# The second chunk's upper rows of the first group are loaded through ScalarE's queue

## The edit

In the second chunk of the first group, the eight loads of the upper rows are issued by ScalarE, and the second bf16 part of the last item (the second batch's last q chunk) is made by ScalarE after these loads instead of ahead of them. GpSimd issues the first chunk's upper rows alone, and then makes its remaining third parts.

```diff
+    def second_part(n):
+        which, cols = columns(n)
+        nc.scalar.wait_ge(rest1, n + 1)
+        nc.scalar.activation(parts[:, which, 1, cols], rest[:, n % 2, :], ACT.Copy).then_inc(part2, 1)
+
+    def last_part():
+        second_part(len(items) - 1)
...
     @block.scalar
     def _(act):
-        for what, n in plan:
+        for what, n in plan[:-1]:
             which, cols = columns(n)
             if what == "rest":
-                act.wait_ge(rest1, n + 1)
-                nc.scalar.activation(parts[:, which, 1, cols], rest[:, n % 2, :], ACT.Copy).then_inc(part2, 1)
+                second_part(n)
                 continue
...
         pool.wait_ge(m["q_filled"], 1)
-        for c in range(NCH):
-            pool.wait_ge(first_stored[c], FIRST_STORED)
-            load_half(pool, 0, 1, upper_in[c], slice(c, c + 1))
-            if c == 0:
-                projected["thirds_left"]()
+        pool.wait_ge(first_stored[0], FIRST_STORED)
+        load_half(pool, 0, 1, upper_in[0], slice(0, 1))
+        projected["thirds_left"]()
...
+        act.wait_ge(first_stored[1], FIRST_STORED)
+        load_half(act, 0, 1, upper_in[1], slice(1, 2))
+        projected["last_part"]()
         for s in range(-LEAD, END):
```

More of the change, by code:

```diff
@@ L500, in thirds_left @@
             third(n)
-    return dict(parts=parts, made=(part1, part2, part3), rest1=rest1, thirds_left=thirds_left, v_copied=v_copied, q2=w["q2"], k2=w["k2"], v2=w["v2"],
+    return dict(parts=parts, made=(part1, part2, part3), rest1=rest1, thirds_left=thirds_left, last_part=last_part, v_copied=v_copied, q2=w["q2"], k2=w["k2"], v2=w["v2"],
                 ready2=w["ready2"], rest=rest, terms=terms, qk=qk)
```

## The program it belongs to

```python
q = query @ wq + query @ Aq @ Bq * LORA_SCALE
k = query @ wk
v = query @ wv + query @ Av @ Bv * LORA_SCALE
q, k, v = (split(q), split(k), split(v))          # 16 heads of 8
q, k = apply_rope(q, sin, cos), apply_rope(k, sin, cos)
scores = jnp.einsum('bhqd,bhkd->bhqk', q, k) / jnp.sqrt(jnp.float32(dh))
scores = jnp.where(causal, -1e9, scores)
out = jnp.einsum('bhqk,bhkd->bhqd', jax.nn.softmax(scores, axis=-1), v)
```

## Where the time went without the edit

| what | value |
| --- | --- |
| median of 3 runs | 812.3 us (809.77 to 813.0) |
| the profiled execution: its time, its span | 813.53 us, 811.7 us |
| busy PE (TensorE) | 678.9 us (84%) |
| busy DVE (VectorE) | 621.2 us (77%) |
| busy ACT (ScalarE) | 491.8 us (61%) |
| busy POOL (GpSimd) | 249.4 us (31%) |
| granted TensorE clock, 40.0 to 48.7 us, 48.7 to 53.1, 53.1 to 74.3 | 0.50, 0.50, 0.50 |

### Its profile

How to read it: one execution, slowest core, us unless ns; L and a number is a source line. 1 busy time by engine, 2 the same in 40 slices (tenths; PEclk the granted TensorE clock), 3 DMA queues, 4 the chain that set the end, 5 groups by cost and what they waited for, 6 DMA issues and landing times. The chain is left out here.

```text
span 811.7 us, 15441 instructions
## 1 busy us (share of the span) xinstructions
PE 678.9 (84%) x5342; PEld 256.6 (32%) x5343; DVE 621.2 (77%) x1516; ACT 491.8 (61%) x660; POOL 249.4 (31%) x529
## 2 busy tenths in 40 slices
PE   5636979988779888898999999999999999641994
PEld 3311222233233322232322222222222221530884
DVE  6878878888856879998799999999999960430564
ACT  1502766766658646666877777777777789300541
POOL 5631233224574422236400000000000000255586
PEclk9955999999989999999999999999999999855998
DMA  5342721211202022220022202010000000513120
GB/s 129 108 115 70 203 75 36 60 29 35 60 1 79 4 59 60 61 60 2 2 79 60 60 2 56 6 48 14 1 2 1 2 3 1 176 58 121 53 85 23
DMA packets 35833, 42.59 MB, mean 52 GB/s; under 512 B 8808, under 2 KB 25753, under 8 KB 35761
## 3 DMA queue, kind: packets, MB, share of 16 engines
q1 hardware_dynamic: 32848, 36.82, 16.8%
q0 software_dynamic: 2304, 3.75, 1.4%
q10 hardware_dynamic: 608, 1.07, 0.6%
HBM read 28.74 MB, written 12.93 MB: 51 GB/s over the span
## 5 line engine op out<-in xcount | busy, mean ns | idle before, releaser
L987 ACT ACTIVATE probs<-st 128x1024 f32<-128x1024 f32 x448 | 393.1, 930 | 129.6 <-PE st L845 127.1
L1101 DVE TENSOR_REDUCE maxima<-mx 128x1 f32<-128x512 f32 x624 | 394.3, 683 | 28.4 <-PE mx L828 25.6
L862 PE MATMUL po<-probs,vt 128*9 128x512 f32 (+3 forms) x1792 | 215.3, 552 | 5.4 <-POOL probs L719 5.0
L828 PE MATMUL mx<-km,qm 64*128 64x512 bf16 (+3 forms) x840 | 157.5, 366 | 42.7 <-DVE maxima L1101 29.4
L845 PE MATMUL st<-qm,km 64*128 64x512 bf16 (+3 forms) x896 | 160.3, 357 | 3.5 <-DMA qe<-mparts 2.0
L845 PE MATMUL st<-qe,ke 64*128 64x512 bf16 (+3 forms) x896 | 160.0, 357 | 0.0
L828 PEld LDWEIGHTS mx<-km,qm 64*128 64x128 bf16 x840 | 47.7, 93 | 244.6 <-issue 132.8
L1097 DVE CUSTOM_DVE_ANT_0 masked_scores<-mask,mx 128x256 bf16<-128x256 f32 (+3 forms) x216 | 96.4, 488 | 25.3 <-PE mx L828 24.3
L700 POOL TENSOR_TENSOR msplit<-negmax,zeros 128x16 bf16<-128x16 f32 x32 | 7.1, 221 | 274.1 <-DVE negmax L1106 274.1
L719 POOL TENSOR_SCALAR_AFFINE_SELECT probs<-probs 128x256 f32<-128x256 f32 x128 | 50.5, 408 | 94.6 <-ACT probs L987 94.3
L845 PEld LDWEIGHTS st<-qm,km 64*128 64x128 bf16 x896 | 45.6, 95 | 42.9 <-ACT probs L987 18.6
(11 more groups left out here) (186 smaller groups left out, 637.4 us busy)
## 6 DMA issues: line engine op xcount, KB each, us to landing
qm<-parts_q SPq DMA_DIRECT2D x60, 96.0 KB
km<-parts_k SPq DMA_DIRECT2D x60, 96.0 KB
w<-in_L_ffn_w SPq DMA_DIRECT2D x8, 512.0 KB, 7.9
qe<-mparts SPq DMA_DIRECT2D x192, 2.0 KB
slots<-no_token SPq DMA_DIRECT2D x1, 2955.5 KB, 15.8
moe_taken<-slots SPq DMA_DIRECT2D x23, 128.5 KB, 2.1
qm<-parts_q SPq DMA_DIRECT2D x30, 64.0 KB
km<-parts_k SPq DMA_DIRECT2D x30, 64.0 KB
```

The lines of the kernel that those rows point to most:

```text
L828: nc.tensor.matmul(bank(key)[:, 0:w], qm[rows, n % SLOTS, qb // QPC, pair, qb % QPC * P:qb % QPC * P + P], km[rows, n % SLOTS, pair, ck * ...
L862: mm = nc.tensor.matmul(po[VW * j:VW * j + VD, q0:CH], vt[:, b, kb, H // 2 * half + PAIRS * g + pair, :], probs[:, (2 * s + pair) % PROBS, ...
L987: nc.scalar.activation(probs[:, (2 * s + pair) % PROBS, :, 0:w], st[pair][:, :, 0:w], ACT.Exp).then_inc(exp_done, 1)
L1101: nc.vector.tensor_reduce(to, scores, X, ALU.max).then_inc(taken(key)[0], 1)
```

## A guess before measuring

VectorE's maxima were taken to pace the opening, where its wait for the second chunk's upper rows lies on the path to the end. Removing most of it gave 812.3 - 3.9 = 808.4 us, range 805.5 to 811.3.

## Timing with the edit

Faster: a run takes 0.75% less time than it did.

The changed kernel takes 806.75 us (median of 12 runs, 805.2 to 809.53), the kernel before 812.43 us (12 runs, 809.77 to 815.15). The ratio is 0.9925, with a 95% interval of 0.9908 to 0.9943: 6.1 us less, by the interval between 4.6 and 7.5. Run once more, the same changed kernel came to a ratio of 0.9951 (0.9933 to 0.9970), 4.0 us less; the experiments come back to the gap.

The account below looks back on a forecast made before the run.

Parts of the forecast that it names:

- The wait that goes: Opening of the attention: most of VectorE's 4.44 us wait for the second chunk's upper rows goes, gaining 3.9 us.
- the named step: In the opening, TensorE turns the first chunk's maxima before its next unit, so some 0.5 us of VectorE's wait stays.
- The start of the loads: ScalarE's eight loads begin near 40.8, when its first copy ends, and take 4.3 us to issue, until near 45.2.
- The landing: The second chunk's upper rows land 2.6 us after the issues end, near 47.8, before VectorE is ready at 48.71.
- The prediction's other case: Group 1's loads, issued meanwhile by SyncE, crowd the upper rows: they land near 49 and the gain is 3 us.
- No cost behind the last part: ScalarE's last part moves to about 45.8, GpSimd's last third to about 47; the split needs GpSimd at 48.71: no cost.
- The rest unaltered: Behind the opening, the rest of the kernel starts 3.9 us earlier and runs as before: 808.4 us.
- The way to slower: ScalarE issues slowly against SyncE's queue, last part and split come late, rows no sooner: 815 us; slower given 0.06.

## Afterwards

### Why the prediction was right in the main and where it missed

**The main cause.** The gain that the runs account for, some 3.9 us, is VectorE's idle time between the first and the second chunk's maxima, where it waited 4.44 us for the second chunk's upper rows. It went because these rows are issued earlier, ahead of most of group 1's loads, and not because they go through ScalarE. The table sets the opening, from the first chunk's negated maxima to the second's, beside the measured time; differences of the opening are against 21.5 us, the mean of two traces before, and the measured ones are the ratio's interval times 812.4 us.

| kernel | opening, us | difference | measured difference, us |
| --- | --- | --- | --- |
| before, two traces | 21.07, 21.97 | | |
| the change, two runs | 17.75, 17.45 | -3.9 | -4.6 to -7.5; -2.4 to -5.4 |
| GpSimd's loads ahead of its last thirds | 17.06 | -4.5 | -1.5 to -5.5 |
| ScalarE's loads at the old, late start | 24.77 | +3.3 | +0.7 to +4.7 |
| before, group 1's loads held | 18.10 | -3.4 | -1.0 to -4.4 |
| the change, group 1's loads held | 17.05 | -4.5 | -4.1 to -7.8 |

The difference of the opening has the measured sign every time and lies inside the interval five times of six. With the loads left on GpSimd's own queue and started early, the time is 0.9957 of the time before; with ScalarE's queue and the late start it is 1.0034, slower than before.

**The wait that goes (right, its size in part by luck).** The prediction put the gain at 3.9 us, by letting VectorE's idle 4.44 us go except for some 0.5 us in which TensorE turns the first chunk's maxima. VectorE's wait for the rows is 1.12 and 0.82 us in two traces of the changed kernel, 4.44 and 5.33 in two before: 3.9 us less on average. Against the one trace that the prediction was read from, the opening fell by 3.3 us. And what is left is not the turning but the rows, which still come late: the opening less VectorE's wait for them is 16.63 or 16.64 us in all four traces, so the turning cost VectorE nothing. It costs 0.4 us (an opening of 17.06, though VectorE waits for no rows) where the rows are in time, as with GpSimd's loads ahead of its last thirds; there the named step is the limit.

**The start of the loads (size off).** The eight loads were to begin when the first of ScalarE's last two second parts ended, 1.7 us behind SyncE's first lower row. They began 0.7 us behind it (38.31 against 37.64), before the activation ahead of them ran at 38.69. The eight issues took 4.8 us (38.31 to 43.07), where 4.3 was said.

**The landing (mis-sized).** The sum added 2.6 us, the landing of SyncE's stores, to the end of the last issue, though the profile counts it from the start of an issue (GpSimd's last issue began at 47.26 before, landed 5.2 us later, and TensorE's weight load follows at 52.50). It took 4.6 us from the end (43.07 to 47.65), or 5.1 from the start, which ate the earlier start: the rows were to be there 0.9 us before VectorE had done with the first chunk's maxima, and came 0.5 us after. The prediction's other case, rows crowded by group 1's loads and a gain of 3 us, is nearer to this trace. With group 1's loads held in the kernel before, GpSimd's last row landed in 2.2 us instead of 5.2. With them held in the changed kernel, the rows still took 4.3 us from the start of the last issue, so group 1's loads are a part of the delay, and the rest of it stays open. The Trainium skill, page "DMA: Bandwidth & Descriptors", section "Issuing engines are not separate DMA queues", says that transfers started by SyncE, ScalarE or GpSimd run on the same 16 DMA engines and interleave; GpSimd's landing of 5.2 us beside group 1's loads and of 2.2 us without them agrees. The same page's section "Issuing engine by pattern" says that the hardware path of SyncE and ScalarE is generally faster. Here the measurement went the other way, from the start of the last issue to the landing: 2.7 us for GpSimd and 5.1 us for ScalarE (42.52 to 47.65) with the early start, 5.2 us and 8.3 us with the late one. For these loads the measurement decides.

**No cost behind the last part (right).** ScalarE's last second part and GpSimd's last third, now behind the loads, were to cost nothing. They ran at 43.12 and until 44.98, and GpSimd's split of the first chunk's maxima waited until 47.35 for VectorE.

**"The rest unaltered" (too simple).** Behind the opening the kernel was to run as before, 3.9 us earlier. The first measured median fell by 5.7 us, against 3.9 forecast. Two runs of the same changed kernel gave ratios of 0.9925 and 0.9951, and their traces differ by 2.4 us between 199 and 278 us, at granted clocks of 0.94 and 1.00 against 0.91 and 0.95. The step that failed is that the rest repeats to the microsecond. Whether a small part of the excess belongs to the change stays open: 0.9951 agrees with the opening alone (3.9 of 812.4 us, 0.9952), the first interval doesn't quite. One sign points to the change: the median time less the opening is 789.2 to 790.6 us in four runs with the loads on ScalarE (the change twice, with group 1's loads held, with the late start), and 790.9 to 792.3 in three with them on GpSimd (before, the early start, group 1's loads held). So a microsecond or so may come from GpSimd being rid of the loads. Each opening is read from one or two traces, and no run tells this from scatter.

**The way to slower (not taken).** The prediction's case for a slower kernel was late rows and a late split. With ScalarE's loads put at the late start, late rows did make the kernel slower than before, by 0.7 to 4.7 us; the early start is what kept that away. The split came at 47.35 and 47.44 us in two traces of the changed kernel, right behind VectorE's maxima.

### What to carry to other kernels

Before a transfer is moved to another engine's queue, move it earlier in its own queue's order and see what is left: here the order alone took the whole wait for the rows away. Ask which transfers it will be in flight with: a hold on loads not needed for some 20 us brought a landing from 5.2 to 2.2 us, where the other queue alone made it worse. For a gain near half a per cent, measure the stretch inside itself in more than one trace: here the rest moved by 2 us between two traces of one kernel.

### What the runs showed of the hardware that was not expected

- ScalarE issued a transfer (38.31) ahead of an activation that stands before it in its program (38.69). The activation behind the transfers waited until they were issued (43.12, idle 3.79 us put down to "issue").
- On ScalarE's queue, in step with SyncE's loads, the last of eight small loads took 8.3 us to land; on GpSimd's, beside the same loads, 5.2 and 6.1 us in two traces. The traces show one difference that no run tested: the eight loads' 288 KB went as 216 packets of 1 or 2 KB on ScalarE's queue and as 88 of 2 or 4 KB on GpSimd's, packets of 16 bytes or less left out.
- TensorE's granted clock fell after TensorE had idled, and how long it then stayed low differed between runs of one kernel. In the kernel before, TensorE sat idle 2.00 us until 221.85, waiting for the exponentials that GpSimd masks; the granted clock was 1.00 (2.4 GHz) until 223, 0.54 and then 0.50 (1.2 GHz) from 223 to 226, and 1.00 again from 227. In the trace of its second run the whole stretch between the same output copies had 0.82 instead of 0.91 and took 32.56 us instead of 30.66.
